# One accumulator bank for the value projection, five for the score tiles, and the projection's four tiles spread over the unit

### What is the reference?

```python
# x (8, 1024, 256), adj (1024, 1024) of zeros and ones, Wq, Wk, Wv (256, 256), all float32
q = jnp.einsum('bnd,ed->bne', x, Wq)
k = jnp.einsum('bnd,ed->bne', x, Wk)
v = jnp.einsum('bnd,ed->bne', x, Wv)
rel = jnp.einsum('bnd,bmd->bnm', q, k)
rel = adj.T[None, :, :] * rel
rel = rel / jnp.linalg.norm(rel, axis=2, keepdims=True)
x = _layernorm(x + jnp.einsum('bnm,bmd->bnd', rel, v), axis=-1)   # eps 1e-5
```

### What was edited?

The ring gets a fifth bank and `fin` keeps one. A `finish` tile then takes the whole bank: the hi by hi and hi by lo products are made by one matmul of 512 columns for each half of the contraction, with the two matmuls of lo by hi (256 columns) in between, and the two halves of the bank are added to x by two VectorE instructions, `add_main` and `add_cross`. The four tiles follow scores tiles 4, 5, 6 and 7, each waiting until the tile before it was added to x. The first of them now also waits for `spread_sums` (`normsq_done`), which the third did before, since the small sums share the bank. The last tile's statistics, the variance and the inverse deviation move into the next unit. The tiles of unit 14, made in the last unit, keep six matmuls of 256 columns, two tiles in the one bank.

```diff
-RING = 4
+RING = 5
...
 def s_bank(u, k, j):
-    return (2 * k + KT + s_place(u, j)) % RING
+    return (TILES * k + KT + s_place(u, j)) % RING
 
 
 def y_bank(w, kw, e):
-    return w * KT + e if before(w, 2) else (2 * (kw - 1) + KT + Y_PLACE[e]) % RING
+    return w * KT + e if before(w, 2) else (TILES * (kw - 1) + KT + Y_PLACE[e]) % RING
...
-        fin = [bank(f"fin{i}") for i in range(2)]
+        fin = bank("fin")
 
         def g_half(t, c):
             return t[:, :, c * P:(c + 1) * P]
 
         def g_bank(c):
-            return fin[c][:, 0:D].rearrange("p (k d) -> p k d", k=KT)
+            return (fin, ring[RING - 1])[c][:, 0:D].rearrange("p (k d) -> p k d", k=KT)
...
+        def fin_of(w, n, part=0):
             if at(w, LAST):
                 return ring[n][:, 0:D]
-            return fin[n // 2][:, (n % 2) * D:(n % 2 + 1) * D]
+            if at(w, LAST - 1):
+                part = n % 2
+            return fin[:, part * D:(part + 1) * D]
 
 
 
@@ -220,9 +225,11 @@
 
         def zt_last(i):
             d, n0, n1 = LAST_PIECES[i]
-            return (zt[0], zt[1], fin[0])[i][:, 0:n1 - n0]
-
-        colsum = fin[1][:, 0:COLS]
+            return (zt[0], zt[1], fin)[i][:, 0:n1 - n0]
+
+        def colsum_of(w):
+
+            return (ring[RING - 1] if at(w, LAST) else fin)[:, 0:COLS]
...
-                        pe.wait_ge(x_added, LAST * NT - 2)
+                        pe.wait_ge(x_added, LAST * NT)
...
-                if n % 2 == 0 and not at(w, 0):
-                    pe.wait_ge(x_added, w * NT + (n + 2 - NT))
-                if n == 2:
+                if n == 0:
                     pe.wait_ge(normsq_done, w * QB + QB)
+                elif not (at(w, LAST - 1) and n % 2):
+                    pe.wait_ge(x_added, w * NT + n)
                 n_ = slice(n * P, (n + 1) * P)
                 o = fin_of(w, n)
-                for d in range(KT):
-                    mm(o, zt_hi[:, d, n_], wv_hl[:, d, 0, :], d == 0, False)
-                    mm(o, zt_hi[:, d, n_], wv_hl[:, d, 1, :], False, False)
-                    last = mm(o, zt_lo[:, d, n_], wv_hl[:, d, 0, :], False, d == KT - 1)
+                if at(w, LAST - 1):
+                    for d in range(KT):
+                        mm(o, zt_hi[:, d, n_], wv_hl[:, d, 0, :], d == 0, False)
+                        mm(o, zt_hi[:, d, n_], wv_hl[:, d, 1, :], False, False)
+                        last = mm(o, zt_lo[:, d, n_], wv_hl[:, d, 0, :], False, d == KT - 1)
+                else:
+                    w_ = [wv_hl[:, d, :, :].rearrange("p h e -> p (h e)") for d in range(KT)]
+                    mm(fin[:, :], zt_hi[:, 0, n_], w_[0], True, False)
+                    for d in range(KT):
+                        mm(o, zt_lo[:, d, n_], wv_hl[:, d, 0, :], False, False)
+                    last = mm(fin[:, :], zt_hi[:, 1, n_], w_[1], False, True)
                 last.then_inc(fin_full, 1)
...
                 rel_x(u, k, 0)
+                scores(u, k, 4)
                 finish(p, 0)
+                rel_x(u, k, 1)
+                scores(u, k, 5)
                 finish(p, 1)
-                scores(u, k, 4)
-                rel_x(u, k, 1)
-                finish(p, 2)
-                finish(p, 3)
-                scores(u, k, 5)
                 rel_x(u, k, 2)
                 project_y(w, kw, 1)
                 scores(u, k, 6)
+                finish(p, 2)
                 rel_x(u, k, 3)
                 scores(u, k, 7)
+                finish(p, 3)
                 rel_x(u, k, 4)
                 rel_x(u, k, 5)
...
                 last_rel_x(1, 1)
+                scores(u, k, 5)
                 finish(p, 2)
                 finish(p, 3)
-                scores(u, k, 5)
                 last_rel_x(0, 2)
...
+                if not at(u, 1):
+                    inverse_deviation(u - 2, k, 0, NT, u - 1)
...
-                inverse_deviation(u - 1, (k - 1) % BODY, 0, NT, u)
                 add_square(u, k, 7)
...
             def column_sums(w, kw):
 
                 dve.wait_ge(added, w * ADDS + ADDS)
-                if not at(w, 0):
+                if at(w, LAST):
+
+                    dve.wait_ge(lo_done, s_order(w, MT - 1) + 1)
+                elif not at(w, 0):
                     dve.wait_ge(normsq_done, w * QB)
                     dve.wait_ge(x_added, w * NT)
-                nc.vector.tensor_reduce(colsum, sqsum[kw % 2][:, :].rearrange("p (c q) -> p c q", q=QUAD),
+                nc.vector.tensor_reduce(colsum_of(w), sqsum[kw % 2][:, :].rearrange("p (c q) -> p c q", q=QUAD),
                                         AX.X, ALU.add, apply_transpose=True).then_inc(colsum_done, 1)
...
-            def add_x(w, kw, n):
+            def narrow(w):
+                return at(w, LAST - 1) or at(w, LAST)
+
+            def add_main(w, kw, n):
                 h = kw % 2
 
-                dve.wait_ge(fin_full, w * NT + (n + 1 if at(w, LAST) else n // 2 * 2 + 2))
+                dve.wait_ge(fin_full, w * NT + (n // 2 * 2 + 2 if at(w, LAST - 1) else n + 1))
                 if n == 0:
                     dve.wait_ge(rnorm_done, w + 1)
                     dve.wait_ge(x_in[h], w * 8 + (8 if h else 16))
                 t = xo[h][:, n, :]
                 nc.vector.scalar_tensor_tensor(t, fin_of(w, n), rnorm[h][:, n:n + 1], t,
+                                               ALU.mult, ALU.add).then_inc(x_added if narrow(w) else main_added, 1)
+
+            def add_cross(w, kw, n):
+                h = kw % 2
+                dve.wait_ge(main_added, w * NT + (n + 1))
+                t = xo[h][:, n, :]
+                nc.vector.scalar_tensor_tensor(t, fin_of(w, n, 1), rnorm[h][:, n:n + 1], t,
                                                ALU.mult, ALU.add).then_inc(x_added, 1)
...
                 mask(u, k, 0)
+                if not at(u, 1):
+                    wait_stats(u - 2, 3)
                 column_sums(p, kp)
+                if not at(u, 1):
+                    tile_aggr(u - 2, k, 3)
+                    variance(u - 2, k, 0, NT)
...
                     shift_of(u - 2, k)
                 rel_split(u, k, 3)
-                add_x(p, kp, 0)
-                add_x(p, kp, 1)
                 mask(u, k, 4)
+                add_main(p, kp, 0)
+                add_cross(p, kp, 0)
+                rel_split(u, k, 4)
                 tile_stats(p, kp, 0)
-                rel_split(u, k, 4)
+                wait_stats(p, 0)
+                mask(u, k, 5)
+                tile_aggr(p, kp, 0)
+                add_main(p, kp, 1)
+                add_cross(p, kp, 1)
+                rel_split(u, k, 5)
                 tile_stats(p, kp, 1)
-                wait_stats(p, 0)
-                add_x(p, kp, 2)
-                tile_aggr(p, kp, 0)
                 wait_stats(p, 1)
-                add_x(p, kp, 3)
+                y_split(w, kw, 1)
                 tile_aggr(p, kp, 1)
-                mask(u, k, 5)
+                mask(u, k, 6)
+                add_main(p, kp, 2)
+                add_cross(p, kp, 2)
+                rel_split(u, k, 6)
                 tile_stats(p, kp, 2)
-                rel_split(u, k, 5)
                 wait_stats(p, 2)
+                mask(u, k, 7)
+                tile_aggr(p, kp, 2)
+                add_main(p, kp, 3)
+                add_cross(p, kp, 3)
+                rel_split(u, k, 7)
                 tile_stats(p, kp, 3)
-                tile_aggr(p, kp, 2)
-                wait_stats(p, 3)
-                y_split(w, kw, 1)
-                tile_aggr(p, kp, 3)
-                mask(u, k, 6)
-                variance(p, kp, 0, NT)
-                rel_split(u, k, 6)
-                mask(u, k, 7)
-                rel_split(u, k, 7)
```

More of the change, by code:

```diff
@@ L178, in build @@
         x_added = sem("x_added")
+        main_added = sem("main_added")
         stats_done = sem("stats_done")
@@ L206, in raw_xn @@
             return raw[i // 2][:, (i % 2) * 2 * D:(i % 2 + 1) * 2 * D].rearrange("p (m d) -> p m d", m=2)
-        def fin_of(w, n):
+        def fin_of(w, n, part=0):
             if at(w, LAST):
                 return ring[n][:, 0:D]
-            return fin[n // 2][:, (n % 2) * D:(n % 2 + 1) * D]
+            if at(w, LAST - 1):
+                part = n % 2
+            return fin[:, part * D:(part + 1) * D]
         LAST_PIECES = ((0, 0, HALF), (1, 0, D), (1, D, HALF))
@@ L774, in unit @@
                     split_xt(u, k, 1)
-                inverse_deviation(u - 1, (k - 1) % BODY, 0, NT, u)
                 add_square(u, k, 7)
             def last(u, k):
-                for j in (1, 2, 3):
+                add_square(u, k, 1)
+                inverse_deviation(u - 2, k, 0, NT, u - 1)
+                for j in (2, 3):
                     add_square(u, k, j)
@@ L863, in move_sums @@
                     dve.wait_ge(colsum_done, w + 1)
-                nc.vector.tensor_copy(moved[i][0:n, :], colsum[n:2 * n, :]).then_inc(moved_done, 1)
```

(29 more changed lines are left out.)

### Where does the old version spend its time?

How to read it: one execution, slowest core, us unless ns; L and a number is a source line. 1 busy time by engine, 2 the same in 40 slices (tenths; PEclk the granted TensorE clock), 3 DMA queues, 4 the chain that set the end, 5 groups by cost and what they waited for, 6 DMA issues and landing times.

```text
span 452.3 us, 7279 instructions
## 1 busy us (share of the span) xinstructions
PE 444.7 (98%) x2160; PEld 376.0 (83%) x2160; DVE 298.3 (66%) x701; ACT 238.8 (53%) x451; POOL 255.9 (57%) x213
## 2 busy tenths in 40 slices
PE   8999999999999999999999999999999999999994
PEld 7888888888888888888888888888888888888884
DVE  3756757576675767757577575766747577575875
ACT  4745446465564735645465454654546455454651
POOL 2684556655474563756547465673647735574542
PEclk9999999999999999999999999999999999999998
DMA  7930103304041121311214121131402304010031
GB/s 240 409 118 2 46 1 129 105 1 139 16 167 52 48 93 46 139 46 46 93 46 139 46 95 44 46 139 46 128 11 93 120 19 139 1 66 30 1 124 64
DMA packets 11252, 37.73 MB, mean 83 GB/s; under 512 B 1248, under 2 KB 1760, under 8 KB 11232
## 3 DMA queue, kind: packets, MB, share of 16 engines
q1 hardware_dynamic: 11088, 37.36, 23.6%
q10 hardware_dynamic: 144, 0.13, 0.1%
HBM read 29.10 MB, written 8.39 MB: 83 GB/s over the span
## 4 chain that ended last, share of the span: by engine, by line
PE 97%; DMA 1%; DVE 1%; issue 0%; SPq 0%; POOLq 0%; POOL 0%; ACT 0%
PE ring L308 49%; PE zt L308 38%; PE fin L308 10%; DMA raw<-xT 1%; DVE xo L889 0%; SPq L248 0%; POOLq L86 0%; POOL rstd L715 0%; DVE xt_hi L815 0%; DVE stats L894 0%; DVE xo L923 0%; ACT zt_hi L547 0%; DVE zt_lo L802 0%; DVE var_eps L904 0%; DVE meanvar L900 0%
## 5 line engine op out<-in xcount | busy, mean ns | idle before, releaser
L723 POOL TENSOR_TENSOR sqsum<-sqsum,sq 128x512 f32<-128x512 f32 x112 | 145.5, 1299 | 162.9 <-ACT sq L601 162.6
L547 ACT ACTIVATE rel_hi<-ring 128x512 fp32r<-128x512 f32 x128 | 76.6, 599 | 192.0 <-DVE ring L826 191.8
L802 DVE TENSOR_TENSOR rel_lo<-ring,rel_hi 128x512 fp32r<-128x512 f32 x128 | 88.5, 691 | 104.8 <-ACT sq L601 96.4
L826 DVE TENSOR_TENSOR ring<-ring,adj_sb 128x512 f32<-128x512 f32 x128 | 88.3, 690 | 31.5 <-PE ring L308 29.7
L308 PE MATMUL ring<-y_hi,xt_hi 128*128 128x512 f32 x256 | 100.0, 391 | 0.0
L308 PE MATMUL ring<-y_lo,xt_hi 128*128 128x512 f32 x256 | 100.0, 390 | 0.0
L308 PE MATMUL ring<-y_hi,xt_lo 128*128 128x512 f32 x256 | 99.6, 389 | 0.0
L308 PE MATMUL zt<-rel_hi,xn_hi 128*128 128x512 f32 (+1 forms) x256 | 98.8, 386 | 0.0
L308 PE MATMUL zt<-rel_lo,xn_hi 128*128 128x512 f32 (+1 forms) x256 | 98.7, 386 | 0.0
L308 PE MATMUL zt<-rel_hi,xn_lo 128*128 128x512 f32 (+1 forms) x256 | 98.7, 386 | 0.0
L601 ACT ACTIVATE sq<-ring 128x512 f32<-128x512 f32 x112 | 66.4, 593 | 0.0
(11 more groups left out here) (62 smaller groups left out, 478.7 us busy)
## 6 DMA issues: line engine op xcount, KB each, us to landing
xo<-x SPq DMA_DIRECT2D x16, 512.0 KB, 3.3
out<-xo SPq DMA_DIRECT2D x15, 512.0 KB, 2.6
raw<-xT SPq DMA_DIRECT2D x14, 512.0 KB, 3.5
raw<-x SPq DMA_DIRECT2D x14, 512.0 KB, 3.3
adj_sb<-adj SPq DMA_DIRECT2D x8, 512.0 KB, 9.0
raw<-xT SPq DMA_DIRECT2D x4, 256.0 KB, 4.6
wqk_sb<-wqk SPq DMA_DIRECT2D x2, 256.0 KB, 2.7
out<-xo SPq DMA_DIRECT2D x3, 128.0 KB, 1.9
```

The costliest lines, as they stand in the source:

```text
L547: return nc.scalar.activation(dst, src, ACT.Copy)
L723: nc.gpsimd.tensor_tensor(sqsum[h][:, :], sqsum[h][:, :], sq[(ADDS * h + j - 1) % 2][:, :], ALU.add).then_inc(added, 1)
L802: return nc.vector.tensor_tensor(dst, src, hi.bitcast(F32), ALU.subtract)
L826: nc.vector.tensor_tensor(t, t, adj_sb[:, j, (k % 2) * HALF:(k % 2 + 1) * HALF], ALU.mult).then_inc(masked, 1)
```

### How long did it take before?

| | before |
|---|---|
| median of 3 runs | 454.35 us |
| the profiled execution's time | 454.13 us |
| its span | 452.3 us |
| TensorE matmuls busy | 444.7 us (98%) |
| VectorE busy | 298.3 us (66%) |
| ScalarE busy | 238.8 us (53%) |
| GpSimd busy | 255.9 us (57%) |
| chain that ended last, TensorE's share | 97% |
| mean granted TensorE clock | 0.996 |

### What happened to the run time?

The edit cost 2.0% of the run time.

The changed kernel takes 463.8 us (median of 5 runs, 463.61 to 464.06), the kernel before 454.35 us. The ratio is 1.0204, with a 95% interval of 1.0193 to 1.0215: slower by about 9.4 us.

The account below looks back on a forecast made before the run. The prediction took TensorE, its matmuls busy 98% of the span, to bound the kernel. It summed 454.35 - 1.5 (wide matmuls) + 7.7 (pauses) + 0.6 (last unit) to about 461.0 us, range 457.0 to 464.5 us.

Parts of the forecast that it names:

- The main cause: At each unit's first projection tile, TensorE waits for the four copies that spread the norms: 0.55 us, 14 times, 7.7 us.
- the forecast 0.55 us: Pause before a unit's first projection tile: 0.38 us, estimated as 0.55 us with the release and refilling of the matmul pipeline.
- The pause does not heal: The copies hang on VectorE and ScalarE work from the unit's own early tiles, so the pause comes 14 times: 7.7 us.
- VectorE's doubled additions: Extra additions in the projection lie off the path, as VectorE is busy only 66% and waits for TensorE at unit starts.
- the step at 1.5 us: Projection tiles: each cost 0.72 us and will cost 0.69 us with wide matmuls, saving about 1.5 us over 56 tiles.
- the wait for the norms: In the last unit, copies end at 426.10 us and the first tile starts at 425.56 us: another 0.6 us.
- all later tiles free of waits: Tiles after the first find their additions done, with half a microsecond or more to spare.
- The opposing case: VectorE reaches the copies 0.4 us or more earlier, no pause: about 452.9 us; chance of faster by over 0.2%: 0.10.

### Why was the prediction right, and where a term was mis-sized?

The prediction was 461.0 us with a range of 457.0 to 464.5 us, slower with a chance of 0.85. The kernel takes 463.8 us.

**The main cause was foreseen.** The small sums share the one projection bank, so the first projection tile of a unit must wait for the four copies that spread the norms. TensorE gets there 0.4 us before they end. Measured, the matmul starts 0.44 us late and its follower another 0.11 us, 0.55 us against the forecast 0.55 us. Of the forecast, 0.38 us came from rows; the 0.17 us for the release and the restart had no row behind it, and that it measured 0.06 + 0.11 us is in part luck. Giving the small sums a bank of their own, with the ring back at four banks and the new order, the wide matmuls and the doubled additions kept, cut the mean unit from 27.93 to 27.36 us and the kernel to 455.7 us. Over 14 units the pause costs 8.0 of the 9.4 us, where 7.7 us were predicted. Moving the first pair of tiles behind scores 4 in the kernel before and adding this wait made it 462.7 us, against 454.8 us beside it.

**The pause does not heal.** The argument was that the copies hang on VectorE and ScalarE work that starts from the same unit's early score tiles, so a late TensorE makes late copies. In the kernel before, the copies start 9.76 us after the unit's reduction of squares (235.14 - 225.38); after, 9.77 us (239.23 - 229.46), and in both the reduction starts 0.55 us ahead of the first matmul of scores 1. The chain rides on TensorE, and the same pause of 0.55 us returns in each of the units 2 to 13.

The wait itself guards a bank, not an address. The Trainium skill, "PSUM — Partial Sum Buffer", section "PSUM bank collisions raise a hardware error", asks for guarding by bank and quadrant of partitions, since two engines in one of them at once raise an error even in disjoint columns. No run here tried to go without, so this case does not show it.

**VectorE's doubled additions are nearly free where they stand.** The prediction put them off the path. They raised VectorE's busy time from 298.3 to 330.7 us. Without them, and with narrow matmuls, the kernel took 465.0 us, not less. One exception is 0.4 us in unit 14, where the copies start 10.16 us after the reduction and not 9.77 us; it goes when additions and matmuls are put back together, and which of the two makes it is not shown.

**The wide matmuls saved what the rows say, a little less than was written.** The prediction put the step at 1.5 us in all. Its own distances between starts (1.36 us for six matmuls of 512 columns, 1.43 us for twelve of 256) give 0.715 - 0.692 = 0.023 us per tile and 1.3 us over 56 tiles, not 1.5. Beside the same kernel with narrow tiles and single additions, the wide form saves 0.088 us in each of the units 2 to 13, 0.022 us per tile, which is 1.2 us over 56. A wide tile takes 0.70 us by its starts, a narrow one alone 0.71 us. The Trainium skill, "TensorE: Matmul & The Clock Gate", section "Back-to-back issue gap", gives a warm isolated gap of N/2.4 + 2.5 ns; an estimate by it is 6 x 109 = 655 ns for a narrow tile against 650 ns for a wide one, a saving of 0.005 us. The measured saving is four times that, and the gaps themselves are longer here (227 and 119 ns against 216 and 109 ns).

**The last unit was mis-sized, and this is the largest miss.** The prediction gave it 0.6 us for the wait for the norms and found all later tiles free of waits, "by my count with half a microsecond or more to spare". The stretch from its reduction of squares to the end grew by 1.75 us. There the tiles come in pairs and both pairs use one bank, where before they had two. The third tile therefore waits for the additions of the first two, which VectorE only starts at 437.85 us, behind five masks and five lo parts: TensorE would start it at 438.20 and starts it at 438.77 us. When the small sums had a bank of their own and the wait for the norms was gone, this tile still started 13.58 us after the reduction, exactly as in the changed kernel, and the stretch to the end stayed 36.81 us long. So the additions set this start, and the predicted 0.6 us was a wait hidden behind it. With the wait for the norms put only into the middle units of the kernel before, the stretch kept its old length, 35.02 us against 35.06 us. Both pauses with their restarts come to 1.4 us. A third one makes the other 0.3 us: the unit's own first projection tile waits for a lo part of zt and starts at 451.92 instead of 451.74 us, its follower another 0.10 us late; the kernel before runs through there.

The additions themselves are late, and the rows point to a small instruction that the change moved. They start 12.66 us after the reduction (437.85 - 425.19), against 11.29 us before (428.53 - 417.24).

```profile
434.14 1.26 DVE L941 SCALAR_TENSOR_TENSOR shift<-meanvar,rstd 128x4 f32<-128x4 f32 x1
...
437.85 0.87 DVE L913 SCALAR_TENSOR_TENSOR xo<-fin,rnorm,xo 128x256 f32<-128x256 f32 x2
```

```profile
428.53 0.87 DVE L889 SCALAR_TENSOR_TENSOR xo<-fin,rnorm,xo 128x256 f32<-128x256 f32 x2
```

The first row is `shift_of` of the unit before last. In the kernel before it runs ahead of the reduction; now it stands between the copies and the next mask, and takes 1.26 us where it takes 0.16 us in the middle units. It ends together with an addition of GpSimd (434.10 + 1.29 us); why it is stretched is not shown. With 0.16 us the additions would, by an estimate from these rows, end 12.66 - 1.10 + 0.87 = 12.43 us after the reduction, before TensorE reaches the third tile at 13.01 us. No run tested this.

The terms measured are 8.0 us for the pauses and 1.75 us for the last unit. The wide form and the new order together give back 0.7 us: without the pause a unit takes 27.36 us on average against 27.40 before. That is 454.35 + 8.0 + 1.75 - 0.7 = 463.4 us. The remaining 0.4 us stays open: the profiled executions reach unit 1's reduction between 33.58 and 34.48 us in six traces, and at 33.61 and 34.16 us in two kernels that are alike up to there, so a single trace cannot charge it to the change. The prediction's own terms, 454.35 - 1.5 + 7.7 + 0.6, make 461.15 us, which it wrote as 461.0.

The opposing case, that VectorE would reach the copies 0.4 us earlier relative to TensorE, did not come about, but moving TensorE the other way did the same: with only the first tile placed one group of six matmuls later the kernel took 456.9 us.

### What carries over to other kernels?

When a small scratch value shares a PSUM bank with a large accumulator, the accumulator's first matmul inherits the end of the scratch value's whole chain. Before merging banks, subtract two times from the profile: when the chain ends, and when the matmul would arrive in the new order. A pause of half a microsecond in a loop whose side chain starts from the same engine's output is paid in every trip, and a bank bought with it (here a fifth ring bank that no matmul had been waiting for) must be worth more than that. Check peeled first and last iterations on their own, since their order and their buffers' lifetimes differ, and ask of every small instruction that moves what stands behind it on its engine.

### What did the runs show of the hardware?

- A pause of the matmul stream costs more than the lateness of its first matmul: the next one follows 0.34 us later where 0.23 us is usual, 0.10 to 0.11 us on top, behind a 512-column matmul and behind a pair of 256-column ones alike. In units 1 and 14 and behind the last unit's first projection matmul it was 0.07 to 0.08 us.
- Matmuls of 512 columns that follow the projection's 256-column ones start 0.23 us apart or a little more for the next six, where 0.227 us is the rule: after the wide tile at 243.53 the next six take 1.38 us (244.23 to 245.61), and after the narrow tile at 243.65 they take 1.39 us (244.36 to 245.75), not 1.36 us. With either form the six cost 0.02 to 0.03 us more there.
- The busy share hid the loss. TensorE reads 97% busy with 8 us of pauses in it, because each matmul's modelled end reaches beyond the start of the next; the chain of the end, 62% against 97%, showed it at once.
